# A Mamba scan's turn reordered on TensorE, with silu from ScalarE's table and the expert rows added inside the turn

**Trace summary.** How to read it: one execution, slowest core, us unless ns; L and a number is a source line. 1 busy time by engine, 2 the same in 40 slices (tenths; PEclk the granted TensorE clock), 3 DMA queues, 4 the chain that set the end, 5 groups by cost and what they waited for, 6 DMA issues and landing times.

```text
span 1385.7 us, 30127 instructions
## 1 busy us (share of the span) xinstructions
PE 1315.5 (95%) x10684; PEld 1036.9 (75%) x10684; DVE 911.9 (66%) x3115; ACT 510.8 (37%) x1096; POOL 654.4 (47%) x801
## 2 busy tenths in 40 slices
PE   7999999999999999899999889999999989999996
PEld 6888889888888888766776556666665556899985
DVE  4666534555555555398999778888888773433356
ACT  2222122222222222243433355555655544444432
POOL 2456423333333333455555135454454456777772
PEclk9999999999999999999999999999999999999998
DMA  9961951111111114600000110101010002223377
GB/s 341 219 58 33 82 110 46 47 47 50 48 51 46 47 47 160 186 10 0 0 0 0 46 48 24 47 25 48 26 46 31 11 10 51 96 101 103 112 245 249
DMA packets 77446, 102.05 MB, mean 74 GB/s; under 512 B 13021, under 2 KB 65260, under 8 KB 77312
## 3 DMA queue, kind: packets, MB, share of 16 engines
q1 hardware_dynamic: 59200, 62.35, 18.5%
q0 software_dynamic: 18112, 37.93, 8.8%
HBM read 64.26 MB, written 35.98 MB: 72 GB/s over the span
## 4 chain that ended last, share of the span: by engine, by line
PE 79%; DVE 10%; issue 5%; POOL 4%; DMA 1%; ACT 0%; SPq 0%; DVEq 0%; POOLq 0%
PE score L1910 46%; PE mixed L1910 17%; PE side L1910 10%; DVE score L1750 4%; PE side L2154 2%; PE side L1920 1%; PE mixed L2364 1%; POOL lists L783 1%; DVE ARENA L1758 1%; DVE WGU L1750 1%; POOL ARENA L818 1%; DVE X L1867 1%; POOL WGU L845 1%; POOL ARENA L881 0%; DVE ARENA L1769 0%
## 5 line engine op out<-in xcount | busy, mean ns | idle before, releaser
L1750 DVE CUSTOM_DVE_ANT_0 score<-score,future_b 128x128 f32<-128x128 f32 (+1 forms) x512 | 167.6, 390 | 41.9 <-PE score L1910 41.4
L845 POOL DMA_INDIRECT XN<-xn_rows,slot_tok x84 | 86.5, 1030 | 211.2 <-PE side L2154 191.9
L853 POOL DMA_INDIRECT y_rows<-sh_gu,slot_row x144 | 144.6, 1004 | 79.6 <-ACT sh_gu L1059 42.8
L881 POOL TENSOR_SCALAR_AFFINE_SELECT ARENA<-ARENA 128x256 f32<-128x256 f32 x256 | 102.7, 425 | 150.5 <-ACT ARENA L1099 150.2
L1910 PE MATMUL score<-xT,HT 128*128 128x128 f32 x912 | 167.1, 275 | 0.0
L1099 ACT ACTIVATE ARENA<-score 128x768 f32<-128x768 f32 x128 | 103.9, 811 | 133.5 <-PE score L1910 133.2
L1910 PE MATMUL score<-ARENA 32*128 32x256 f32 (+1 forms) x2048 | 126.6, 353 | 24.5 <-DVE WGU L1750 13.1
L783 POOL DMA_INDIRECT lists<-token_no,w_in x128 | 125.3, 979 | 34.7 <-issue 30.4
L1910 PEld LDWEIGHTS score<-xT,HT 128*128 128x128 f32 x912 | 133.9, 192 | 0.0
L818 POOL TENSOR_TENSOR ARENA<-tri_le,DT 128x1024 bf16<-128x1024 bf16 x48 | 90.2, 1894 | 88.8 <-PE mixed L1910 35.7
L1059 ACT ACTIVATE sh_gu<-mixed 128x256 f32<-128x256 f32 x144 | 55.2, 383 | 207.2 <-PE mixed L1910 207.1
(11 more groups left out here) (312 smaller groups left out, 2831.3 us busy)
## 6 DMA issues: line engine op xcount, KB each, us to landing
WGU<-in_gu SPq DMA_DIRECT2D x8, 1024.0 KB, 14.3
WGU<-y_rows SPq DMA_DIRECT2D x32, 256.0 KB, 3.1
ARENA<-y_rows SPq DMA_DIRECT2D x32, 256.0 KB, 4.1
xn_rows<-XN SPq DMA_DIRECT2D x24, 256.0 KB, 2.3
X<-in_u SPq DMA_DIRECT2D x16, 256.0 KB, 7.2
ARENA<-in_dn SPq DMA_DIRECT2D x8, 512.0 KB
x_parked<-X SPq DMA_DIRECT2D x4, 1024.0 KB, 27.1
X<-x_parked SPq DMA_DIRECT2D x4, 1024.0 KB, 11.1
```

What stands on the lines that cost most here:

```text
L845: x["got"][j % ring].mark(eng.indirect_dma_start(XG[l][j % ring], None, xn_rows[l], bass.IndirectOffsetOnAxis(slot_tok[:, col:col + 1], 0)))
L853: x["out"][j % YRING[l]].mark(eng.indirect_dma_start(y_rows[g], bass.IndirectOffsetOnAxis(slot_row[:, col:col + 1], 0), yo(l, j), None))
L881: ins = eng.affine_select(out=m, in_=m, compare_op=ALU.is_ge, fill=0.0, base=0, pattern=[[0, 2], [1, P]], channel_multiplier=-1)
L1750: ins = eng.tensor_tensor_reduce(s, s, future, -1.0, BIG, ALU.add, ALU.min, NM[:, c, j, at:at + 1])
```

**Timings so far.**

| what | value |
|---|---|
| the three runs | 1383.21, 1383.34, 1386.38 us |
| the profiled execution, and its span | 1387.43 us, 1385.7 us |
| TensorE matmul busy over the span | 1315.5 us (95%) |
| VectorE, ScalarE, GpSimd busy over the span | 911.9 (66%), 510.8 (37%), 654.4 us (47%) |
| busy of 20 us in the scan (680 to 700 us): TensorE, VectorE, ScalarE, GpSimd | 19.90, 18.59, 7.28, 10.76 us |
| busy of 20 us in the scan's drain (780 to 800 us), in the same order | 16.65, 14.27, 7.48, 2.16 us |
| busy of 20 us in attention (840 to 860 us), in the same order | 19.29, 17.37, 11.89, 10.08 us |
| the scan's turns in the trace | from about 593 to 774 us; the first products of y start at 690.17 us in one turn and at 702.07 us in the next |

**Task.**

```python
z, x, B_toks, C_toks, dt_toks = jnp.split(u @ W_in.T, ...)
xBC = silu(causal_conv4(concat([x, B_toks, C_toks])) + conv_b)
dt = softplus(dt_toks + dt_bias); dA = exp(dt * -exp(A_log))
S = S * dA_t + einsum('bh,bn,bhp->bhpn', dt_t, B_t, x_t)   # step by step over 256 tokens
y_t = einsum('bhpn,bn->bhp', S, C_t)
out = ((y + D_param * xh) * silu(z)) @ W_out.T
# and beside it: x = x + out + shared + sum of two chosen experts' rows times their weights
```

**Modification.** On TensorE the projection of z moves ahead of the state, the state stands next to the products of y, and the products with the carried state follow all others of the turn. ScalarE computes silu itself from the table for it, with a change to that table and back to the exponential's in each turn; VectorE's silu and the halvings that went with tanh are gone. VectorE adds the expert rows in the scan's turns, where the kernel before did it after the scan. GpSimd builds the first decay factors before the last expert tiles' stores, and ScalarE and TensorE begin the first sequence in the last expert tiles. The norms of sequences 0 and 1 go into the scan's drain, and the last output projection follows the first queries and keys. Buffers are laid out anew for this (the decay factors, the convolution).

```diff
         stored_tiles(0, NJ - 1)
-        load_y0(of(0))
-        load_y0(of(1))
+        for n in range(NSEQ):
+            load_y0(of(n))
         for n in range(NSEQ):
             store_xn1(of(n))
-            if of(n + 2):
-                load_y0(of(n + 2))
...
         def carry_factors(r):
             M["ed"].wait(eng, r.n)
-            M["ct"].wait(eng, r.n)
+            M["xs"].wait(eng, r.n)
             M["ce"].mark(eng.tensor_tensor(CE, CE, CT[r.u][:, P:SEQ].unsqueeze(1).broadcast_to([P, MH // 2, P]), ALU.mult))
...
-            if BEHIND[0] <= j < NJ + BEHIND[0] - 1:
+            if BEHIND[0] <= j < NJ + BEHIND[0] - 2:
                 store_tile(0, j - BEHIND[0])
         eng.wait_ge(s_sp, 3 + 2 * PIECES)
-        EX[0]["dn"].wait(eng, NJ - 1)
+        EX[0]["wu"].wait(eng, WHOLE - 1)
         decay_factors(of(0), range(PIECES))
+        store_tile(0, NJ - 2)
         store_tile(0, NJ - 1)
-        EX[0]["wu"].wait(eng, WHOLE - 1)
         for u in range(2):
             aug = VA[u].rearrange("p c h d -> p (c h) d")
             eng.memset(aug[:, :, DH:DH + 1], 1.0).then_inc(s_fill, 1)
             eng.memset(aug[:, :, DH + 1:2 * DH], 0.0).then_inc(s_fill, 1)
+        pipelined(eng, NSEQ, 2, mamba, hold=1)
+        norm_stage(1, of(0))
+        mamba(None, of(NSEQ - 1))
+        norm_stage(1, of(1))
         eng.memset(NM.rearrange("p c j q -> p (c j q)"), 0.0).then_inc(s_fill, 1)
-        pipelined(eng, NSEQ, 2, mamba)
...
-                if step == 4 and c:
+                if step == 4 and c and c.n > 1:
                     norm_stage(1, c)
...
             M["y"].wait(eng, r.n, 1)
             M["ed"].mark(act(CE.rearrange("p h t -> p (h t)"), bank[6][:, 0:MH // 2 * P], ACT.Exp))
+            table_of(ACT.Silu)
+
+        def turned_b(r):
 
             M["gtr"].wait(eng, r.n)
             M["st"].wait(eng, r.n, 1)
-            M["bs"].mark(act(BS, bank[6][:, SEQ:SEQ + MS], ACT.Copy, scale=0.5))
-
-        def conv_tanh(r):
+            M["bs"].mark(act(BS, bank[6][:, SEQ:SEQ + MS], ACT.Copy))
+
+        def table_of(function):
+
+            at = 0 if function == ACT.Exp else 1
+            act(rs[:, 7, at:at + 1], conv_b[:, 0:1], function)
+
+        def conv_silu(r):
+
+            eng.wait_ge(M["cv"].sem, (r.n + 1 + M["cv"].credit) * M["cv"].step - 1)
+            M["yg"].wait(eng, r.n, 2)
+            act(XS[r.u].rearrange("p k t -> p (k t)"), CV[:, 0:2, :].rearrange("p k t -> p (k t)"), ACT.Silu)
             M["cv"].wait(eng, r.n)
-            M["xs"].wait(eng, r.n, 1)
-            M["th"].mark(act(TH.rearrange("p c t -> p (c t)"), CV.rearrange("p c t -> p (c t)"), ACT.Tanh, scale=0.5))
+            act(BT[r.u][0:MS, :], CV[0:MS, 2, :], ACT.Silu)
+            act(CT[r.u][0:MS, :], CV[MS:P, 2, :], ACT.Silu)
+            M["xs"].mark(act(CT[r.u][MS:P, P:SEQ], CV[MS:P, 2, P:SEQ], ACT.Silu))
 
...
             M["y"].wait(eng, r.n, 1)
-            M["ss"].mark(act(SS.rearrange("p h d -> p (h d)"), bank[6][:, 0:MH // 2 * MP], ACT.Copy, scale=0.5))
-
-        def z_tanh(r):
+            M["ss"].mark(act(SS.rearrange("p h d -> p (h d)"), bank[6][:, 0:MH // 2 * MP], ACT.Copy))
+
+        def z_silu(r):
 
             M["z"].wait(eng, r.n)
-            M["sz"].wait(eng, r.n, 1)
-            M["zt"].mark(act(ZT.rearrange("p k t -> p (k t)"), bank[1][:, :], ACT.Tanh, scale=0.5))
+            M["yg"].wait(eng, r.n, 1)
+            M["sz"].mark(act(SZ.rearrange("p k t -> p (k t)"), bank[1][:, :], ACT.Silu))
+
+        starts = lambda r: r and isinstance(r.n, int) and r.n == 0
 
         def mamba(new, conv, r, old):
             if r:
-                decays(r)
+                if not starts(r):
+                    decays(r)
+                turned_b(r)
             if conv:
-                conv_tanh(conv)
+                conv_silu(conv)
+            if new and not starts(new):
+                conv_first(new)
             if r:
+                z_silu(r)
+                if isinstance(r.n, int) and r.n == NSEQ - 1:
+                    norm_copies(of(0))
                 state_copy(r)
-            if r:
-                z_tanh(r)
-            if new:
-                conv_first(new)
+                table_of(ACT.Exp)
...
             if t == NJ + 2:
-                act(rs[:, 7, 0:1], conv_b[:, 0:1], ACT.Exp)
+                table_of(ACT.Exp)
+                conv_first(of(0))
             tiles(*stages)
+        decays(of(0))
         pipelined(eng, NSEQ, 4, mamba)
 
...
-        def conv_silu(r):
-
-            M["th"].wait(eng, r.n)
-            M["y"].wait(eng, r.n, 2)
-            stt(BT[r.u][0:MS, :], TH[0:MS, 2, :], 1.0, CV[0:MS, 2, :], ALU.add, ALU.mult)
-            stt(CT[r.u][0:MS, :], TH[MS:P, 2, :], 1.0, CV[MS:P, 2, :], ALU.add, ALU.mult)
-            M["ct"].mark(stt(CT[r.u][MS:P, P:SEQ], TH[MS:P, 2, P:SEQ], 1.0, CV[MS:P, 2, P:SEQ], ALU.add, ALU.mult))
-            M["xs"].mark(stt(XS[r.u].rearrange("p k t -> p (k t)"), TH[:, 0:2, :].rearrange("p k t -> p (k t)"), 1.0,
-                             CV[:, 0:2, :].rearrange("p k t -> p (k t)"), ALU.add, ALU.mult))
-
-        def z_silu(r):
-            M["zt"].wait(eng, r.n)
-            M["yg"].wait(eng, r.n, 1)
-            M["sz"].mark(stt(SZ.rearrange("p k t -> p (k t)"), ZT.rearrange("p k t -> p (k t)"), 1.0, bank[1][:, :],
-                             ALU.add, ALU.mult))
-
         def add_y(r):
             M["o"].wait(eng, r.n)
+            if not (isinstance(r.n, int) and r.n == NSEQ - 1):
+                A["comb"].wait(eng, r.n)
             xs = X[:, bass.ds(r.n * CH, CH), :].rearrange("p c d -> p (c d)")
             M["add"].mark(tt(xs, xs, bank[0][:, :], ALU.add))
 
@@ -1701,42 +1709,35 @@
                 conv_taps(conv)
             if r:
                 scan_parts(r)
-            if conv:
-                conv_silu(conv)
             if old:
                 add_y(old)
             if r:
-                z_silu(r)
+                combine(r)
+
+        def combine(r):
+            ch = A["cchain"]
+            ch.start(eng, r.n)
+            for c in range(CH):
+                xs = X[:, bass.ds(r.n * CH + c, 1), :].rearrange("p a d -> p (a d)")
+                for k in range(TOPK):
+                    A["y"][r.u][k].wait(eng, r.i)
+                    ins = stt(xs, (Y1, Y2)[k][r.u][:, c, :], cw[k][:, bass.ds(r.n * CH + c, 1)], xs, ALU.mult, ALU.add)
+                    if k == 0:
+                        ch(ins)
+            A["comb"].mark(ins)
+            ch.end()
...
-            if c and c.n > 1:
-                combine(c, [0])
             if b and not a:
                 place_tokens(1, NSEQ // 2 - 1)
             if b:
                 maxima(b, 1, 0)
-            if c and c.n > 1:
-                combine(c, [1])
+            if c and c.n == 4:
+                M["add"].wait(eng, NSEQ - 1)
+                combine(of(NSEQ - 1))
             if b:
                 maxima(b, 1, 1)
...
         pipelined(eng, NSEQ, 4, mamba, hold=2)
+        stats_stage(of(0))
         gate_y(of(NSEQ - 2))
-        combine(of(0))
+        norm_apply(1, of(0))
         scan_parts(of(NSEQ - 1))
-        stats_stage(of(0))
         add_y(of(NSEQ - 2))
-        z_silu(of(NSEQ - 1))
-        norm_apply(1, of(0))
+        stats_stage(of(1))
         gate_y(of(NSEQ - 1))
-        combine(of(1))
         add_y(of(NSEQ - 1))
-        stats_stage(of(1))
         start_lists(1)
         eng.wait_ge(s_hmask, 8)
...
-            M["ss"].wait(eng, r.n)
-            M["ce"].wait(eng, r.n)
...
             for c in range(CH):
                 for h in range(MH):
-                    if c == 1 and h == MH - 1:
-                        eng.wait_ge(M["y"].sem, (r.n + 1 + M["y"].credit) * M["y"].step - 1)
                     mm(place_y(h, c), XD[:, c, h, :], WM[:, c, h, :], c == 0 and h < 2, False)
-                carried(c)
+            M["ss"].wait(eng, r.n)
+            M["ce"].wait(eng, r.n)
+            unfuse(eng)
+            carried(0)
+            eng.wait_ge(M["y"].sem, (r.n + 1 + M["y"].credit) * M["y"].step - 1)
+            unfuse(eng)
+            carried(1)
 
         def mamba(new, conv, r, old):
-            if r:
+            if r and not (isinstance(r.n, int) and r.n == 0):
                 decay_sums(r)
             if old:
                 project_y(old)
@@ -2135,10 +2134,13 @@
                 M["cv"].wait(eng, new.n, 1)
                 M["proj"].mark(project(new, (4,)))
             if r:
-                state(r)
                 if not (isinstance(r.n, int) and r.n == 0):
                     M["sz"].wait(eng, r.n, 1)
                     M["z"].mark(project(r, (0, 1)))
+                if isinstance(r.n, int) and r.n == NSEQ - 1:
+                    M["xd"].wait(eng, r.n)
+                    norm_stage(1, of(0))
+                state(r)
                 scan_y(r)
...
+        EX[0]["yo"].wait(eng, NJ - 2)
+        decay_sums(of(0))
         M["z"].mark(project(of(0), (0, 1)))
         EX[0]["yo"].wait(eng, NJ - 1)
```

(90 more changed lines are left out.)

**After the run.** The kernel now needs 0.57% less time.

The changed kernel took 1376.95 us (median of five runs, 1371.37 to 1381.35) against 1386.38 us before in the same rounds (1383.21 to 1387.80): ratio 0.9943, 95% interval 0.9923 to 0.9962. It is faster, by 5 to 11 us and not by the 20 us forecast, and its median lies 1 us above the range. The forecast counted from 1383.34 us; in these rounds the kernel before took 3 us more.

The account below looks back on a forecast made before the run. The prediction took TensorE to bound the scan and summed 8.5 us (turns), 4 (start), 4 (drain) and 3.5 (attention) to 20 us off 1383.34 us: 1363 us, range 1350 to 1376.

Parts of the forecast that it names:

- The step that TensorE's order is the bound of a turn: In the scan: TensorE is the bound, with work in 19.90 of 20 us and a turn of about 11.9 us.
- The step of 0.5 to 0.6 us a turn, 8 to 9 us in all: Scan turns: 0.84 us of gaps removed less an estimated 0.3 us wait, over 16 turns.
- the move of z: In each scan turn: the gaps before z (0.17 us) and between z and y (0.33 us) go away.
- the collecting of the products with the carried state: In each scan turn: two 64x64 weight changes saved (0.34 us), a wait between the carried halves added (0.3 us).
- The step that VectorE stays just under TensorE's turn: In the scan: VectorE loses silu, gains 1.92 us of expert rows a turn and should not become the bound.
- ScalarE's two table loads a turn fall into its waits: In the scan: two 1.28 us loads, one waiting for the turned B, one before the next decays; not the bound.
- The start, counted at some 4 us: Start of the scan: some 4 us less by estimate, as the first convolution and decay factors begin earlier.
- The drain, counted at 4 us: After the scan: of 5.6 us between the last products of y and the first queries, about 4 us go.
- attention, at 3.5 us: Attention turns: VectorE loses 1.92 us of work each, TensorE has 0.7 of 20 us idle; 3 to 4 us gained overall.

**Why the forecast had the direction right and the size wrong.**

The kernel got faster, as forecast, but by 0.6% (first measurement 1376.95 us against 1386.38, ratio 0.9943; second 1380.53 against 1387.07, ratio 0.9954) where 20 us, 1.4%, were expected. The main causes of what was gained: in the traces the scan's first sequence is ready 3.5 us sooner, and 13 of its turns take 2.6 us less through one move alone, z's projection next to the other projection. The main causes of what is missing: the drain and attention, counted at 7.5 us, gave nothing (0.7 us longer from sequence 13's products to the end), and the turns, counted at 8.5 us, gave about a third of it, because the collected carried products cost more than the shape changes that they saved.

- The step that TensorE's order is the bound of a turn: right. With the expert rows cut to one feature VectorE had 1 us to spare a turn, and 13 turns stayed at 154.25 us. With TensorE's old order put back and all else as changed, they took 156.82 us (156.86 before).
- The step of 0.5 to 0.6 us a turn, 8 to 9 us in all: wrong; it was 0.2 us a turn, 2.6 us in 13. Of it the move of z, counted at its two gaps of 0.17 and 0.33 us, came out within 0.1 us: the stretch from the projection to y fell from 5.08 to 4.68 us. The term that failed is the collecting of the products with the carried state, counted as two saved 64x64 shape changes of 0.17 us less a wait of 0.3, so as nearly nothing. From the first product of y to the next decay sums a turn took 1.91 and 2.06 us in turn before, and 2.04 and 2.37 us after, 0.22 us more on average. The gap of 0.37 us between the carried halves uses up both saved changes; the loads of the 16 products took 0.91 us in one group and 0.42 in each of two groups of eight before; and in every second turn 0.50 us pass before the decay sums where it was 0.32. With the products of y alone put back to the old order, with its two more shape changes, 13 turns took 153.54 us, 0.7 less than the changed kernel's 154.25: the wait between the halves is there too, but other products stand between them and no gap is seen.
- The step that VectorE stays just under TensorE's turn, and that ScalarE's two table loads a turn fall into its waits: right, though VectorE only just (busy 133.3 of 140 us of the scan). The rows took 3.13 us a turn and not the 1.92 they had taken in the drain. With TensorE's old order and both table loads a turn was as long as before the change.
- The start, counted at some 4 us: right in size, 3.5 us by the trace (23.41 to 19.89 us from the first projection to the first products of y), and 19.7 to 21.1 us in all seven traces with the new start. The forecast named no row for it, and which of its edits gave it was not taken apart.
- The drain, counted at 4 us, and attention, at 3.5 us: wrong; from sequence 13's products to the end it is 635.7 us before and 636.5 us after, 634.6 in a second trace. The drain's step took the 5.6 us between the last products of y and the first queries as the thing to save. The queries do follow 3.4 us closer upon the last y, but the new order puts expert rows and statistics ahead of the gate on VectorE; TensorE stood 3.15 us, the next eight matmuls took 3.78 us instead of 1.99 at a granted clock of 0.76, and the drain got 2.3 us longer. With the gate put first one trace's drain was 5.8 us shorter than the changed kernel's, but the time was not: 1381.48 us against 1380.53 in the same rounds. Two traces from these rounds, one of each order, lost the same 5 us of clock in 60 us of the drain and behind it (granted clock 0.91, 0.91 and 0.91 by 20 us with the gate first, 0.83, 1.00 and 0.91 without); an earlier trace with the gate first kept its gain to the end, but its scan had begun 7.3 us later. Why the time doesn't fall stays open.
- In attention the forecast took TensorE's 0.7 of 20 us idle for waits on VectorE's expert rows. Ten turns took 223.85 us before and 224.18 us after, with 1.92 us less of VectorE's work in each: the rows were never on its path.

The Trainium skill, "TensorEngine Tiling (Array Packing)", section "Gotcha 1: PSUM Pressure", says that different row tiles cannot use one PSUM bank at the same time and that software must see to it; the two carried halves use different rows of the array and one bank, and the kernel's wait between them is that care. The trace shows its price, a gap of 0.37 us where one half follows right upon the other; no run leaves the wait out.

**What to carry to other kernels.**

A shape change saved on TensorE is worth its gap only if the new order brings no wait of TensorE on itself into the open: count the gap that the wait makes, keep other products between what waits and what it waits for, and look at what stands at the loop's end. An engine's idle share in a stage is no gain to be had; look for the wait that names the engine whose work you take away. In a drain put what the busiest engine waits for first, but check by the time of many runs and not by one trace whether it is kept: here the same stretch ahead of the scan differed by 9 us between executions, as much as the whole change gained.

**What the runs showed of the hardware.**

A one-column addition on VectorE lasted 1.25 us beside GpSimd's bfloat16 multiply and ended with it (686.71 + 1.25 = 687.96; 685.25 + 2.69 = 687.94), as if it had waited for it to be done. The multiply took 2.69 us, as it did beside the full rows, where others of its kind took 1.89. The Trainium skill, "SBUF — State Buffer", section "Who interferes with whom", says that VectorE and GpSimd contend only over a port pair that they share, and that it is an exclusive lock; the common end fits that. It cost no time here: 13 turns took 154.25 us with the full rows and with one column.

A table change on ScalarE took 1.28 us, and the next activation began 1.30 us after the load's start (689.56 to 690.86); two a turn made TensorE's turn no longer (156.82 us in 13 with TensorE's old order, 156.86 without the loads).

In the first five runs of the changed kernel the time went with the mean granted clock, from 1371.37 us at 0.994 to 1381.35 us at 0.987; in the later ones only roughly (1390.57 us at 0.988 and 1382.85 us at 0.985 with the gate first).
